# Four rounds of four units instead of six runs, with x loads earlier and r's store later

### Which function is being tuned?

```python
ei = jnp.broadcast_to(slots[:, :, None, :], (b, n, n, d))
ej = jnp.broadcast_to(slots[:, None, :, :], (b, n, n, d))
edge_out = _mlp(jnp.concatenate([ei, ej], axis=-1), We1, be1, ge, bge, We2, be2)
w = adjacency * (1.0 - jnp.eye(n, dtype=slots.dtype))
messages = jnp.einsum('bij,bijd->bid', w, edge_out)
delta = _mlp(jnp.concatenate([slots, messages], axis=-1), Wn1, bn1, gn, bgn, Wn2, bn2)
return slots + delta
```

### What does the change do?

A quad has four rounds of four units. In each round the fourth unit's edge product stands behind the round's small products, and the sums of the round before follow at the end. Some small products (the transposes of n1, of the messages and of r) go to the head of a round. ScalarE's copies and VectorE's `finish` move to the places that fit. The ring of x has five buffers instead of four, and SyncE issues x's load at the head of a quad; the loads of the next quad's `gmov` and `lsta` come ahead of r's store and load.

```diff
@@ -22,11 +22,10 @@
 K_ROWS = 114
 SLOT = 32
 GS = 132
-RUNS = ((0, 3), (3, 6), (6, 8), (8, 11), (11, 14), (14, 16))
-RUN_LAG = 1
+ROUNDS, ROUND = 4, 4
 U_RING = 3
 Z_RING = 8
-X_RING = 4
+X_RING = 5
 
 
 NEWTON_C = (0.5 ** (1 / 3), 1.0, 2.0)
@@ -81,9 +80,9 @@
 
         return self.unit(u) + 1
 
-    def run_count(self, r):
-
-        return self.c * len(RUNS) + r + 1
+    def round_count(self, r):
+
+        return self.c * ROUNDS + r + 1
 
 
 def schedule(iteration):
@@ -295,16 +294,17 @@
                 if k.exists():
                     load_g(k, 1)
                     load_s(k, 1)
+                if (k + 3).exists():
+                    load_x(k + 3)
+                if (k + 1).exists():
+                    store_std(k + 1)
                 if (k - 2).exists():
                     store_out(k - 2)
                 if (k + 1).exists():
-                    store_std(k + 1)
+                    load_g(k + 1, 0)
+                    load_s(k + 1, 0)
                     store_rT(k + 1)
                     load_r(k + 1)
-                    load_g(k + 1, 0)
-                    load_s(k + 1, 0)
-                if (k + 3).exists():
-                    load_x(k + 3)
                 if (k + 2).exists():
                     store_products(k + 2)
 
@@ -373,7 +373,7 @@
 
                 pool.wait_ge(x_in[k.ring(X_RING)], k.slot_count(X_RING))
                 if (k - 2).exists():
-                    pool.wait_ge(sum_done, (k - 2).run_count(5))
+                    pool.wait_ge(sum_done, (k - 2).round_count(3))
                 w = xin[:, k.ring(X_RING), :, XW:XW + 64]
                 nc.gpsimd.tensor_tensor(wsel[k.ring(2)][:, :, 0:4].rearrange("q (a t) p -> q a t p", a=2),
                                         w.unsqueeze(3).to_broadcast([128, 2, 64, 4]),
@@ -466,7 +466,7 @@
                 nc.scalar.copy(rT[:].rearrange("q p (tq pt) -> q p tq pt", tq=4), src).then_inc(rT_done, 1)
 
             def copy_messages(k, pair):
-                act.wait_ge(sum_done, k.run_count(3 * pair + 2))
+                act.wait_ge(sum_done, k.round_count(2 * pair + 1))
                 if (k - 1).exists():
                     act.wait_ge(mT_full, (k - 1).count())
                     act.wait_ge(vb_done, (k - 1).count())
@@ -523,27 +523,27 @@
 
             def iteration(k):
                 for u in range(UNITS):
-                    if k.exists():
-                        if u == 0 and k.c == 0:
-                            act.wait_ge(ones_done, 1)
-                        edge_gelu(k, u)
-                    if u == 1 and (k - 1).exists():
-                        copy_messages(k - 1, 1)
-                    if u == 3 and (k + 2).exists():
-                        copy_abT(k + 2)
-                    if u == 5:
+                    if u == 7:
                         if (k + 1).exists():
                             act.wait_ge(rT_full, (k + 1).count())
                         if (k - 1).exists():
                             copy_mT(k - 1)
                         if (k + 1).exists():
                             copy_rT(k + 1)
+                    if u == 15 and (k - 1).exists():
+                        node_gelu(k - 1)
+                    if k.exists():
+                        if u == 0 and k.c == 0:
+                            act.wait_ge(ones_done, 1)
+                        edge_gelu(k, u)
+                    if u == 1 and (k + 2).exists():
+                        copy_abT(k + 2)
+                    if u == 3 and (k - 1).exists():
+                        copy_messages(k - 1, 1)
                     if u == 10 and k.exists():
                         copy_messages(k, 0)
                     if u == 11 and (k + 2).exists():
                         copy_ab(k + 2, p[:])
-                    if u == 13 and (k - 1).exists():
-                        node_gelu(k - 1)
 
             schedule(iteration)
 
@@ -704,11 +704,11 @@
                 for u in range(UNITS):
                     if k.exists():
                         scale(k, u)
-                    if u == 0 and k.c == 0:
+                    if u == 5 and k.c == 0:
                         dve.wait_ge(fold_full, 1)
                         nc.vector.tensor_copy(wc[:], p[:, 0:D])
                         nc.vector.tensor_copy(v_r[:], p[:, D:2 * D]).then_inc(fold_done, 1)
-                    if u == 2 and (k - 2).exists():
+                    if u == 5 and (k - 2).exists():
                         finish(k - 2)
                     if u == 10:
                         if (k + 2).exists():
@@ -775,15 +775,15 @@
                                             start=True, stop=True)
                 last.then_inc(u_full, 1)
 
-            def weighted_sum(k, run):
-                if run == 0:
+            def weighted_sum(k, r):
+                if r == 0:
                     pe.wait_ge(wsel_done, k.count())
-                if run == 3:
+                if r == 2:
                     pe.wait_ge(ms_done[0], k.count())
-                elif run == 0 and (k - 1).exists():
+                elif r == 0 and (k - 1).exists():
                     pe.wait_ge(ms_done[1], (k - 1).count())
                 ws = wsel[k.ring(2)][:].rearrange("q t s -> q (t s)")
-                for u in range(*RUNS[run]):
+                for u in range(ROUND * r, ROUND * r + ROUND):
                     pe.wait_ge(g_done, k.unit_count(u))
                     tq = u % 4
                     for tl0 in range(2):
@@ -839,11 +839,71 @@
             variances(Quad(1), p[:, 256:384])
             pe.wait_ge(gmov_const, 1)
 
+            def fold_weights():
+                pe.wait_ge(w2_loaded, 16)
+                pe.wait_ge(fold_in, 1)
+                nc.tensor.matmul(p[:, 0:D], w2[:, WE2T:WE2T + D], wn1[:, 1], start=True, stop=True)
+                nc.tensor.matmul(p[:, D:2 * D], w2[:, BE2_BC:BE2_BC + D], wn1[:, 1], start=True,
+                                 stop=True).then_inc(fold_full, 1)
+
             def iteration(k):
-
                 nxt, two, prev, old = (k + 1).exists(), (k + 2).exists(), k - 1, k - 2
-                for run, (first, end) in enumerate(RUNS):
-                    for u in range(first, end):
+
+                def products_ahead(r):
+
+                    if r == 0 and old.exists():
+                        if nxt:
+                            pe.wait_ge(ab_done, k.c + 1)
+                        transpose_n1(old)
+                    if r == 2:
+                        if old.exists():
+                            pe.wait_ge(out_done, old.count())
+                        elif k.c == 0:
+                            pe.wait_ge(fold_done, 1)
+                        else:
+                            pe.wait_ge(abT_done, (k + 2).count())
+                        if prev.exists():
+                            transpose_messages(prev)
+                        if nxt:
+                            transpose_r(k + 1, p[:, 256:384])
+
+                def products_within(r):
+
+                    if r == 0 and two:
+                        if old.exists():
+                            pe.wait_ge(g2_done, old.count())
+                        elif k.c == 0:
+                            pe.wait_ge(ve_done, 2)
+                        else:
+                            pe.wait_ge(ab_done, k.c + 1)
+                        feature_products(k + 2)
+                    if r == 1:
+                        if two:
+                            pe.wait_ge(abT_done, (k + 2).count())
+                        if k.c == 0:
+                            fold_weights()
+                        if old.exists():
+                            node_output(old)
+                    if r == 2:
+                        if prev.exists():
+                            pe.wait_ge(mT_done, prev.count())
+                        if nxt:
+                            pe.wait_ge(rT_done, (k + 1).count())
+                        if prev.exists():
+                            node_hidden(prev)
+                        if two:
+                            variances(k + 2, p[:, 256:384])
+                    if r == 3 and two:
+                        if prev.exists():
+                            pe.wait_ge(h_read, prev.count())
+                        pe.wait_ge(ve_done, (k + 2).count())
+                        node_products(k + 2, p)
+
+                for r in range(ROUNDS):
+                    products_ahead(r)
+                    for u in range(ROUND * r, ROUND * r + ROUND):
+                        if u == ROUND * r + ROUND - 1:
+                            products_within(r)
                         if k.exists():
                             if k.unit(u) == 1:
                                 pe.wait_ge(ab_done, 1)
@@ -853,53 +913,10 @@
                             if k.unit(u) == 8:
                                 pe.wait_ge(gmov_const, 2)
                             u_product(k, u)
-                    if run == 0 and k.c == 0:
-                        pe.wait_ge(w2_loaded, 16)
```

(49 more changed lines are left out.)

### What does the profiler show before the change?

One profiled execution on the slowest core, in us unless ns is written; L12 is line 12 of the kernel. 1 busy time (PEld: TensorE's weight loads), 2 busy tenths in 40 slices (PEclk: granted clock), 3 DMA queues, 4 the chain that ended last, 5 costly groups with the idle time before them and its releaser, 6 DMA issues.

```text
span 724.0 us, 25722 instructions
## 1 busy us (share of the span) xinstructions
PE 694.2 (96%) x10924; PEld 556.9 (77%) x10924; DVE 653.7 (90%) x817; ACT 607.7 (84%) x775; POOL 461.8 (64%) x825
## 2 busy tenths in 40 slices
PE   3799999999999999999999999999999999999995
PEld 3578878788887788887878888878788777888763
DVE  6599999999999999998999999999899999999994
ACT  5688888888889888888888888888888988888893
POOL 2656668766667866666866666776666786666612
PEclk9799999999999999999999999999999999999998
DMA  6786767877776877677787677687768677776720
GB/s 209 158 179 146 158 156 159 184 176 159 149 173 140 179 177 165 154 160 157 161 183 172 150 164 162 156 179 175 161 144 173 155 169 176 166 162 136 154 68 15
DMA packets 176306, 114.39 MB, mean 158 GB/s; under 512 B 54848, under 2 KB 165440, under 8 KB 176192
## 3 DMA queue, kind: packets, MB, share of 16 engines
q1 hardware_dynamic: 174624, 112.43, 70.1%
q10 hardware_dynamic: 1568, 0.33, 0.3%
HBM read 81.27 MB, written 31.46 MB: 156 GB/s over the span
## 4 chain that ended last, share of the span: by engine, by line
PE 81%; DVE 14%; issue 1%; DMA 1%; ACT 1%; POOL 0%; POOLq 0%
PE up L773 32%; PE msg L793 30%; DVE z L646 13%; PE p L754 4%; PE p L736 2%; PE p L737 2%; PE p L809 2%; PE p L810 2%; PE p L743 2%; PE p L741 2%; PE p L816 1%; PE p L802 1%; PE p L822 1%; DMA store_r<-rT 1%; ACT g L491 1%
## 5 line engine op out<-in xcount | busy, mean ns | idle before, releaser
L646 DVE TENSOR_TENSOR z<-up,rwa 128x1024 f32<-128x1024 f32 x512 | 595.5, 1216 | 45.3 <-PE up L773 42.6
L491 ACT ACTIVATE g<-z 128x1024 f32<-128x1024 f32 x512 | 534.7, 1064 | 97.4 <-DVE z L646 88.3
L773 PE MATMUL up<-gmov,lsta 114*128 114x512 f32 x1024 | 300.4, 419 | 5.9 <-issue 2.5
L793 PE MATMUL msg<-g,wsel 128*32 128x129 f32 x8192 | 266.6, 276 | 1.8 <-ACT ms L473 0.8
L773 PEld LDWEIGHTS up<-gmov,lsta 114*128 114x128 f32 x1024 | 181.6, 195 | 81.2 <-DVE z L646 30.3
L793 PEld LDWEIGHTS msg<-g,wsel 128*32 128x32 f32 x8192 | 213.4, 109 | 35.8 <-issue 21.4
L402 POOL TENSOR_TENSOR vpe<-mv,eps 128x2 f32<-128x2 f32 x32 | 6.3, 196 | 174.9 <-DVE mv L629 174.9
L346 POOL TENSOR_TENSOR nt<-nt,ve 128x128 f32<-128x128 f32 x93 | 42.8, 460 | 7.3
L345 POOL TENSOR_TENSOR nt<-y 128x128 f32<-128x128 f32 x93 | 37.2, 400 | 9.4 <-DVE y L571 4.5
L347 POOL TENSOR_TENSOR nt<-newton_c,nt 128x128 f32<-128x128 f32 x93 | 37.3, 401 | 7.3
L330 POOL TENSOR_TENSOR ab_hl<-ab,ab_hl 128x512 fp32r<-128x512 f32 x31 | 40.1, 1293 | 2.5
(11 more groups left out here) (116 smaller groups left out, 670.9 us busy)
## 6 DMA issues: line engine op xcount, KB each, us to landing
gmov<-store_ab SPq DMA_DIRECT2D x64, 512.0 KB, 5.7
xin<-in_xw SPq DMA_DIRECT2D x32, 576.0 KB, 7.0
store_ab<-ab_hl SPq DMA_DIRECT2D x32, 512.0 KB, 3.8
gmov<-store_ab SPq DMA_DIRECT2D x64, 256.0 KB, 6.1
lsta<-store_s SPq DMA_DIRECT2D x128, 64.0 KB
store_s<-s_hl SPq DMA_DIRECT2D x31, 256.0 KB, 2.6
out_x<-outs SPq DMA_DIRECT2D x32, 128.0 KB, 4.0
rwa<-store_r SPq DMA_DIRECT2D x32, 64.0 KB, 1.8
```

The lines of the kernel that those rows point to most:

```text
L491: nc.scalar.activation(g[:, slot, :, 0:D], z[:, slot], ACT.Gelu).then_inc(g_done, 1)
L646: nc.vector.tensor_tensor(z[:, u % Z_RING], up[k.unit(u) % U_RING][:], rv.unsqueeze(2).to_broadcast([128, TILES, D]), ALU.mult).then_inc(z ...
L773: last = nc.tensor.matmul(up[n % U_RING][:, 4 * par:4 * par + 4, :].rearrange("q t f -> q (t f)"), selector[:, h], gmov[pair][0:K_ROWS, 2 ...
L793: last = nc.tensor.matmul(msg[32 * c:32 * c + 32, 0:D + 1], ws[:, at0:at0 + 32], g[:, u % Z_RING, tile, 0:D + 1], start=(u % 8 == 0 and tl ...
```

### How fast was the old version?

| quantity | before |
|---|---|
| time, median of three runs | 727.05 us |
| profiled execution, time and span | 726.22 us, 724.0 us |
| TensorE matmuls busy | 694.2 us, 96% of the span |
| VectorE busy | 653.7 us, 90% |
| ScalarE busy | 607.7 us, 84% |
| GpSimd busy | 461.8 us, 64% |
| VectorE scaling of the units, 512 instructions | 595.5 us |
| share of TensorE in the chain that ended last | 81% |

### Faster or slower?

The edit saved 0.79% of the run time.

| | before | after |
|---|---|---|
| time, median of four runs each | 727.54 us | 720.96 us (719.83 to 723.63) |
| ratio after to before, 95% interval | | 0.9921 (0.9897 to 0.9946) |
| span of the profiled execution | 724.0 us | 721.5 us |
| TensorE matmuls busy | 694.2 us | 683.1 us |
| VectorE busy | 653.7 us | 654.1 us |

The kernel is 6.6 us faster; 13 us were forecast. TensorE still sets the pace. The first fence has two quads of the kernel after in the view of busy time by stretch: the stretch and its length, then PE, PEld, DVE, ACT and POOL busy, then the granted clock, the DMA share and GB/s.

The account below looks back on a forecast made before the run. TensorE was taken to bound the kernel: 21.4 us a quad, less about 0.7 us for starts, plus 0.2 us for restarts and 0.1 to 0.2 us of waiting, gives 21.0 us; over 32 quads about 13 us less, 714 us (703 to 729).

Parts of the forecast that it names:

- TensorE as what sets the pace: In a steady-state quad of 21.4 us TensorE is busy 21.32 us, so only its savings count, until VectorE takes over.
- Two pairs of group starts saved, about 0.7 us: On TensorE, four rounds instead of six runs save two pairs of edge-product and sum starts, about 0.7 us a quad.
- about 0.2 us for restarts: Inside rounds, edge products start again behind the small products, mostly the narrow variance products, costing 0.2 us a quad.
- TensorE then at about 20.8 us: TensorE's need per quad after saved starts and added restarts: some 20.8 us, with VectorE's 19.95 us close.
- A wait of 0.1 to 0.2 us a quad for the fourth unit's buffer: With three buffers, the fourth unit awaits the first's scaling; small products cover most, leaving 0.1 to 0.2 us a quad.
- The step that failed: The sum over TensorE's work and the buffer wait: 21.0 us a quad, 0.4 us less, times 32 quads about 13 us.
- the other side: The outcome against the forecast gain: about 745 us through r's late transfer; slower by over 1% had chance 0.11.
- The rival, r landing late at a quad's head: If r lands a microsecond or more late, VectorE idles at each quad's head: about 745 us; slower by over 1% 0.11.
- The earlier x load takes nothing off the path: Issuing x's load earlier was claimed to take nothing off the path that TensorE sets, so no gain.

### Why was the prediction right in its direction and twice too large?

**The main cause of the measured outcome.** Four rounds make TensorE's work in a quad about 0.6 us shorter, but 13.9 us of the 19.4 us that this is worth over 32 quads (0.59 us each by the table below, and 726.55 less 707.11 us by the runs) were lost again to a new stall: at unit 8 TensorE now stands before the loads of the quad's second half have landed, because they are issued right behind a 512 KB store (the last of them, for `lsta`, lands 0.09 us before TensorE goes on, in each of 28 quads). The store stood ahead of them before the change too; the change took away the slack that hid it. With this store moved behind the loads, and nothing else changed, the kernel took 707.11 us instead of 720.96 us, 0.9736 of the kernel before instead of 0.9921, and the stall was gone from the trace.

One quad by the chain of waits, with its pieces added up:

| us in one quad | before (330.15 to 351.53) | after, a short quad (336.21 to 357.39) | after, a long quad (399.59 to 421.47) | store behind the loads (348.25 to 369.04) |
|---|---|---|---|---|
| edge products | 8.97 | 8.56 | 8.55 | 8.28 |
| weighted sums | 7.88 | 7.60 | 7.60 | 7.60 |
| small products | 4.48 | 4.88 | 4.89 | 4.90 |
| stalls named "issue" | 0.04 | 0.12 | 0.84 | 0 |
| quad | 21.38 | 21.18 | 21.88 | 20.79 |

**TensorE as what sets the pace: right.** It was busy 21.32 us of a 21.4 us quad, and with the stall removed it is busy in all of 20.80 us (338.51 to 359.31 us), VectorE in 19.99 us of them. VectorE never took over.

**Two pairs of group starts saved, about 0.7 us, less about 0.2 us for restarts, TensorE then at about 20.8 us: right in the sum, in part by luck.** The sums gave exactly their part: four groups of 1.90 us instead of four of 1.46 and two of 1.02 us, 0.28 us less. The edge products gave 0.69 us with the stall out of the way. About 0.3 us of that is not a start: before, one quad's sixth unit began 0.04 us late and took 0.74 us, where a fourth unit that nothing holds up takes 0.47 us. The small products cost 0.42 us more, which the prediction had only as 0.2 us for restarts of the edge products: where they stand at the head of a round, they bear the start behind the sums themselves (0.37 us instead of 0.22 us for two transposes, twice a quad), while the edge products behind them then start for nothing (1.40 instead of 1.60 us). The first feature product took 0.54 instead of 0.43 us for another reason: its weights now wait for ScalarE's GELU of the node MLP, 5.1 us in 19 quads (L736 in the fence below). A cost twice as high as estimated and a gain that was not in the sum made up for each other. So a start is paid by whatever follows the sums; it moves and is not saved by a transpose put between. The Trainium skill, "TensorEngine Tiling (Array Packing)", Key Properties, says that changing the tiling mode drains the engine; the trace fits that, since the 128-column products pay 0.15 to 0.2 us behind the 32-column sums and nothing behind one another, though no run here separates a drain from a late weight load.

**A wait of 0.1 to 0.2 us a quad for the fourth unit's buffer: right in mechanism, and not what was missing.** With the small products put behind the fourth unit this wait came to light in every round, 0.39 us of idle TensorE each time, and the kernel took 772.35 us. In the changed order the fourth unit takes 0.47 us in two rounds and 0.67 us in two. One of the latter stands behind the 64-column variance products. In the other its weights load at 354.74 us, about 0.1 us after the round's first scaling ends (two scalings of 2.36 us in all start at 353.46 us), so that one may still hold some 0.2 us of the wait.

**The step that failed: the sum ended with TensorE's and VectorE's work, and took the operands as there.** The prediction looked at r's transfer only as a way to the other side and at x's load only for a gain. It put the loads for units 8 to 15 at nothing; they are issued when the last unit of the quad before has been scaled and are needed two rounds later. The shorter rounds are the smaller part of what went wrong: unit 8 is needed 9.51 us after that scaling instead of 9.83 us. The larger part is that the change makes the loads land later, 9.85 us after that scaling instead of 7.97 us (medians of 26 quads). With the new order of transfers alone, and the six runs kept, it was 9.21 us, which took the slack from 1.95 to 0.62 us without any change in the time; in that order x's load of 576 KB is issued 3.1 us after the scaling, close behind these loads, and no longer 6.9 us ahead of it. The other 0.64 us goes along with the store, which in the rounds is issued 0.13 us ahead of the scaling's end instead of 0.80 us. With the store and x's load both behind them the last load lands after 7.45 us. No run moves x's load alone, so its part is argued from the order.

Between 55 and 640 us the chain after lists 10.1 us of stalls at this one place, up to 1.27 us each, and in the 28 quads the six edge products behind it took 1.64 us on average where they take 1.40 us without a stall, 6.8 us in all. Both went when the store was moved. Together they are 16.9 us, and the profiled executions of the two kernels differ by 17.1 us (spans of 721.5 and 704.4 us). The medians differ by only 13.9 us since the profiled execution of the kernel after was the longest of its four, 723.63 us. The Trainium skill, "DMA: Bandwidth & Descriptors", Two DMAs through the same engine are not ordered, says that within one queue of one DMA engine descriptors start in order but are pipelined; the trace agrees so far as the 256 KB loads landed 6.5 us after their issue behind the store and 5.8 us ahead of it, and the store itself 3.5 and 6.1 us.

**The rival, r landing late at a quad's head: it didn't happen.** From 200 to 600 us VectorE waited for r's load once, for 0.8 us, as the second of these lines of the waits after shows (waited for: us in total, times, longest); the first is the wait of the feature products named above:

```profile
PEld p L736 <- ACT g2T L485: 5.1, 19, 0.3
DVE z L646 <- DMA rwa<-store_r: 0.8, 1, 0.8
```

**The earlier x load takes nothing off the path: no gain in the kernel before, but it is not free, and the rounds need the new order as a whole.** With the new order of the transfers and five x buffers in the kernel before, the time was 726.75 us beside 726.55 us. With the rounds alone, the transfers in the order of before, it was 780.2 us: r is copied later in the rounds, and as long as the next quad's loads wait behind r's store, they come too late for its first unit. The two halves of the change have to be made together.

### What carries over to other kernels?

When the busiest engine is made faster, list every transfer that it waits for with the time from issue to landing and the time from issue to first use, and not just the transfers that the change touches; the one with the least slack takes the gain. Do this again after every reordering of transfers, even one that leaves the time as it was: here such a reordering took two thirds of the slack unseen. A large store that nobody is waiting for belongs behind the loads that somebody is. And a stall that the profile names "issue" and that keeps coming at the same instruction, with a length that changes, can be a hidden wait, as it was here: read in the program what that instruction waits for.

### What was not expected of the hardware?

Entering the 32-column sums and leaving them each cost TensorE 0.14 to 0.2 us whatever stands on the other side, at a granted clock of 1.00 (2.4 GHz) in every quad shown. After the change the quads between the start-up and the end took from about 21.0 to 22.3 us, measured from one quad's last mean on VectorE to the next one's, though TensorE was busy for the same time to 0.02 us in the two shown. In the quad with the stall of 1.27 us the last `lsta` load landed 10.7 us after the issue of the half's first load, where the median of the quads is 9.6 us, and the store ahead of it took 5.0 us where the median is 3.5 us. Why the same transfers vary by a microsecond from quad to quad, no run here shows.
